# Reordering the position-and-key mixer stage of a macaron block: half-width gate and key matmuls, position sums on TensorE

## The edit

The mixer's operations are put in a new order, and some move between engines.
- The position phases are no longer turned to feature-major. Position values, sines and cosines stay token-major: `position_memory` makes the sum over tokens with a triangular matrix, a matrix of ones and sums of tiles from GpSimd, where VectorE scanned. Two VectorE scans and sixteen turning matmuls go; VectorE gains one sum of the two products. The bias of the position values becomes a matmul with one row.
- VectorE computes turns and angles of the phases between the steps of the norm; gate and key matmuls run in halves of 256 tokens, the first half behind the turn of the first two tiles.
- ScalarE does the gate's Gelu first, then sines and tanhs of positions, gates and keys from one table set (loaded by a Silu of one column), then the branch's Gelu. The absolute value for the key cosine moves to VectorE.
- GpSimd takes the gate weights and the clearing of the selection matrices early; filling them stands behind the root of the gate sums.
- The turn of the linear attention's weights moves behind the key sums; several filler matmuls leave.

```diff
+def tile_sums(n, sums, src):
+    pool.wait_ge(pos_in.sem, pos_in.at(n + 1))
+    pool.tensor_tensor(sums[:, 0, :], src[:, 0:D], src[:, D:2 * D], ALU.add).then_inc(pos_tiles.sem, 1)
+    pool.wait_ge(pos_tiles.sem, pos_tiles.at(2 * n + 1))
+    pool.tensor_tensor(sums[:, 1, :], sums[:, 0, :], src[:, 2 * D:3 * D], ALU.add).then_inc(pos_tiles.sem, 1)
...
 inverse_root("u")
+gate_weights()
+clear_rows(pool, m, zeroed)
+tile_sums(0, sin_sums, sin_in)
+tile_sums(1, cos_sums, cos_in)
+add_norm()
+gate_root()
 pool.wait_ge(v_zero.sem, v_zero.at())
 pool.memset(m.v_wide[:, :, :, DH:DH + 1], 1.0).then_inc(v_one.sem, 1)
-add_norm()
...
 select_rows(pool, m, zeroed, selected)
-key_weight()
...
+def position_inputs():
+    dve.wait_ge(pv_ps.sem, pv_ps.at())
+    for n, (dst, table) in enumerate(((sin_in, m.pos_sin), (cos_in, m.pos_cos))):
+        dve.wait_ge(tables.sem, tables.at(n + 1))
+        dve.tensor_tensor(dst[:, :], pv_bank[:, :], table[:, :], ALU.mult).then_inc(pos_in.sem, 1)
+def gated_values():
+    dve.wait_ge(gate_done.sem, gate_done.at())
+    dve.tensor_scalar(gate_plus[:, :], gate[:, :], 1.0, None, ALU.add).then_inc(gate_plus_done.sem, 1)
...
+    dve.wait_ge(gate_plus_done.sem, gate_plus_done.at())
+    dve.scalar_tensor_tensor(out=kvg[:, :], in0=value_bank[:, :], scalar=m.b_kv[:, 0:1], in1=gate_plus[:, :],
+                             op0=ALU.add, op1=ALU.mult).then_inc(kvg_done.sem, 1)
...
+def position_product(n):
+    dst, table = ((pos_s, m.pos_sin), (pos_c, m.pos_cos))[n]
+    dve.wait_ge(pos_mem_ps.sem, pos_mem_ps.at(n + 1))
+    dve.tensor_tensor(dst[:, :], x_bank[n][:, :], table[:, :], ALU.mult).then_inc(pos_mul.sem, 1)
+def position_sum():
+    dve.wait_ge(pos_mul.sem, pos_mul.at())
+    dve.tensor_tensor(pos_all[:, :, :].rearrange("p t d -> p (t d)"), pos_s[:, :], pos_c[:, :], ALU.add)\
+        .then_inc(pos_all_done.sem, 1)
...
 whole_turns()
-norm_stats("u", x_tile, ffn_ps["a"])
-norm_apply("u", x_tile, u, range(NT))
-angle_parts()
-gate_weights()
+pair_stats("u", 0, x_tile, ffn_ps["a"])
+angle_part(0)
+norm_apply("u", x_tile, u, (0, 1))
+pair_stats("u", 1, x_tile, ffn_ps["a"])
+angle_part(1)
+norm_apply("u", x_tile, u, (2, 3))
+angle_part(2)
+angle_bounds()
 dve.wait_ge(cols_ps.sem, cols_ps.at())
 dve.tensor_copy(m.max_rows[:, :], small_bank[:, 1:2]).then_inc(cols_done.sem, 1)
-position_memory()
+position_inputs()
 gated_values()
-key_retrieval()
+key_size()
+key_input(0)
+key_input(1)
+gate_ones()
+key_memory(0)
+key_memory(1)
+gate_bound()
+key_products()
+position_product(0)
+position_product(1)
+branch_weights()
+position_sum()
+key_weight()
 norm_stats("bl", u_tile, bl_done, blend)
 norm_apply("bl", u_tile, z, range(NT))
 linear_weights()
...
+act.activation(warm[:, 0:1], m.half_pi[:, :], ACT.Gelu)
 turned("a", turn_bank)
 turned("u", turn_bank)
-act.wait_ge(constants.sem, constants.at())
-act.activation(warm[:, 0:1], m.half_pi[:, :], ACT.Sin)
 for c, pair in enumerate(PAIRS):
     act.wait_ge(z_done["u"].sem, z_done["u"].at(2 * c + 2))
     act.activation(m.x[:, pair, :], tile3(x_bank[c][:, 0:HALF], 2), ACT.Copy).then_inc(x1_done.sem, 1)
+act.wait_ge(mixer_loaded.sem, mixer_loaded.at())
+act.wait_ge(gh_ps.sem, gh_ps.at())
+act.activation(gh[:, :], w_bank[:, :], ACT.Gelu, bias=m.b_g1[:, 0:1]).then_inc(gh_done.sem, 1)
+act.activation(warm[:, 1:2], m.half_pi[:, :], ACT.Silu)
 act.wait_ge(angle_done.sem, angle_done.at())
 act.activation(m.pos_sin[:, :], angle[:, 3, :], ACT.Sin).then_inc(tables.sem, 1)
 act.wait_ge(size_done.sem, size_done.at())
 act.activation(m.pos_cos[:, :], size[:, :], ACT.Sin, bias=m.half_pi[:, 0:1], scale=-1.0)\
     .then_inc(tables.sem, 1)
-act.activation(warm[:, 1:2], m.half_pi[:, :], ACT.Gelu)
-act.wait_ge(mixer_loaded.sem, mixer_loaded.at())
-act.wait_ge(gh_ps.sem, gh_ps.at())
-act.activation(gh[:, :], w_bank[:, :], ACT.Gelu, bias=m.b_g1[:, 0:1]).then_inc(gh_done.sem, 1)
-act.wait_ge(kt_ps.sem, kt_ps.at())
-act.activation(kt[:, :], turn_bank[0][:, :], ACT.Tanh, bias=m.b_k[:, 0:1]).then_inc(kt_done.sem, 1)
-act.wait_ge(bh_ps.sem, bh_ps.at())
-act.activation(bh[:, :], x_bank[1][0:D // 2, :], ACT.Gelu, bias=m.b_b1[:, 0:1]).then_inc(bh_done.sem, 1)
 act.wait_ge(gate_w_done.sem, gate_w_done.at())
 act.wait_ge(gate_ps.sem, gate_ps.at())
 act.activation(gate[:, :], turn_bank[1][:, :], ACT.Tanh, bias=m.half_bg2[:, 0:1], scale=0.5)\
     .then_inc(gate_done.sem, 1)
-act.wait_ge(branch_ps.sem, branch_ps.at())
-act.activation(gate_col[:, :], small_bank[:, 0:NT], ACT.Tanh, bias=m.half_bg2[:, 0:1], scale=0.5)\
-    .then_inc(gate_col_done.sem, 1)
-act.activation(branch_col[:, :], small_bank[:, NT:2 * NT], ACT.Tanh, bias=m.half_bb2[:, 0:1], scale=0.5)\
-    .then_inc(branch_done.sem, 1)
+act.wait_ge(kt_ps.sem, kt_ps.at())
+act.activation(kt[:, :], turn_bank[0][:, :], ACT.Tanh, bias=m.b_k[:, 0:1]).then_inc(kt_done.sem, 1)
 act.wait_ge(kt_done.sem, kt_done.at())
-act.activation(kt_size[:, :], kt[:, :], ACT.Abs).then_inc(kabs_done.sem, 1)
 act.activation(m.key_sin[:, 1:S + 1], kt[:, :], ACT.Sin, scale=PI).then_inc(key_done.sem, 1)
 act.wait_ge(kabs_done.sem, kabs_done.at())
 act.activation(m.key_cos[:, 1:S + 1], kt_size[:, :], ACT.Sin, bias=m.half_pi[:, 0:1], scale=-PI)\
     .then_inc(key_done.sem, 1)
-act.wait_ge(pos_ret_ps.sem, pos_ret_ps.at())
+act.wait_ge(gate_col_ps.sem, gate_col_ps.at())
+act.activation(gate_col[:, :], small_bank[:, 0:NT], ACT.Tanh, bias=m.half_bg2[:, 0:1], scale=0.5)\
+    .then_inc(gate_col_done.sem, 1)
+act.wait_ge(bh_ps.sem, bh_ps.at())
+act.activation(bh[:, :], w_bank[0:D // 2, :], ACT.Gelu, bias=m.b_b1[:, 0:1]).then_inc(bh_done.sem, 1)
+act.wait_ge(branch_ps.sem, branch_ps.at())
+act.activation(branch_col[:, :], small_bank[:, NT:2 * NT], ACT.Tanh, bias=m.half_bb2[:, 0:1], scale=0.5)\
+    .then_inc(branch_done.sem, 1)
+act.wait_ge(pos_all_done.sem, pos_all_done.at())
 act.wait_ge(scal_done.sem, scal_done.at())
 for i in range(NT):
-    act.activation(z[:, i, :], pv_bank[:, i * P:(i + 1) * P], ACT.Copy, scale=w0[:, i:i + 1])\
+    act.activation(z[:, i, :], pos_all[:, i, :], ACT.Copy, scale=w0[:, i:i + 1])\
         .then_inc(pw_done.sem, 1)
...
+def cols(c):
+    return slice(c * HALF, (c + 1) * HALF)
+def gate_hidden(c):
+    pe.wait_ge(zt_done["u"].sem, zt_done["u"].at(c + 1))
+    pe.matmul(w_bank[:, cols(c)], m.w_g1[:, 0, :], m.u_t[:, 1 + c * HALF:1 + (c + 1) * HALF],
+              start=True, stop=False)
+    return pe.matmul(w_bank[:, cols(c)], m.w_g1[:, 1, :], m.u_t[:, cols(c)], start=False, stop=True)
+def keys(c):
+    return pe.matmul(turn_bank[0][:, cols(c)], m.w_mk[:, :], m.u_t[:, 1 + c * HALF:1 + (c + 1) * HALF],
+                     start=True, stop=True)
+def position_memory(n, src, sums):
+    where = x_bank[n]
+    pe.wait_ge(x1_done.sem, x1_done.at(n + 1))
+    pe.wait_ge(pos_in.sem, pos_in.at(n + 1))
+    pe.matmul(where[:, :], m.causal[:, :], src[:, :], start=True, stop=False, skip_group_check=True)
+    pe.matmul(where[:, D:2 * D], m.ones[:, :], src[:, 0:D], start=False, stop=False, skip_group_check=True)
+    pe.wait_ge(pos_tiles.sem, pos_tiles.at(2 * n + 2))
+    pe.matmul(where[:, 2 * D:], m.ones[:, :], sums[:, :, :].rearrange("p t d -> p (t d)"),
+              start=False, stop=True, skip_group_check=True).then_inc(pos_mem_ps.sem, 1)
...
-add_rows(x_bank[1], m.x[:, 2:4, :])
 pe.wait_ge(ones_done.sem, ones_done.at())
 pe.wait_ge(tern_loaded.sem, tern_loaded.at())
 add_bias(x_bank[0], m.ffn_row[:, :], half)
 turn("a", z, turn_bank, 0)
-pe.wait_ge(phase_loaded.sem, phase_loaded.at())
-transpose_tiles(pe, phase_bank, phases, m.ident[:, :]).then_inc(phases_ps.sem, 1)
-add_bias(x_bank[1], m.ffn_row[:, :], half)
+add_rows(x_bank[1], m.x[:, 2:4, :])
 turn("a", z, turn_bank, 1)
 pe.wait_ge(weff_done.sem, weff_done.at())
-tokens_by(m.w_eff, "a", x_bank, ffn_ps["a"])
+pair_by(m.w_eff, "a", x_bank, ffn_ps["a"], 0)
+add_bias(x_bank[1], m.ffn_row[:, :], half)
+pair_by(m.w_eff, "a", x_bank, ffn_ps["a"], 1)
 pe.wait_ge(rows_done.sem, rows_done.at())
 pe.wait_ge(delta_done.sem, delta_done.at())
 pe.matmul(small_bank[:, 1:2], max_row[0:1, :, :].rearrange("p h c -> p (h c)"), m.ones[0:1, 0:1],
           start=True, stop=True).then_inc(cols_ps.sem, 1)
+pe.wait_ge(mixer_loaded.sem, mixer_loaded.at())
 turn("u", u, turn_bank, 0)
+pe.matmul(pv_bank[:, :], one, again(m.b_pv_row[:, :], NT), start=True, stop=False, skip_group_check=True)
+gate_hidden(0)
 turn("u", u, turn_bank, 1)
-pe.wait_ge(mixer_loaded.sem, mixer_loaded.at())
-pe.wait_ge(zt_done["u"].sem, zt_done["u"].at())
-pe.matmul(pv_bank[:, :], m.w_pv[:, :], tokens, start=True, stop=True).then_inc(pv_ps.sem, 1)
-pe.matmul(w_bank[:, :], m.w_g1[:, 0, :], tokens, start=True, stop=False)
-pe.matmul(w_bank[:, :], m.w_g1[:, 1, :], shifted, start=False, stop=True).then_inc(gh_ps.sem, 1)
-pe.matmul(turn_bank[0][:, :], m.w_mk[:, :], tokens, start=True, stop=True).then_inc(kt_ps.sem, 1)
-pe.wait_ge(x1_done.sem, x1_done.at())
```

(116 more changed lines are left out.)

97 lines of the change are left out of this document (45 added, 52 removed).

## The computation

```python
x = x + 0.5 * ternary_ffn(layernorm(x))
u = layernorm(x)
pos_cos, pos_sin = cos(pos_phases[:L]), sin(pos_phases[:L])
pos_values = u @ Wpv + bpv
pos_ret = (pos_cos * cumsum(pos_cos * pos_values, 1) + pos_sin * cumsum(pos_sin * pos_values, 1)) / sqrt(D)
key_ph = tanh(u @ Wk + bk) * pi
key_cos, key_sin = cos(key_ph), sin(key_ph)
gh = gelu(concat([u, shift1(u)], -1) @ Wg1 + bg1)
value_gates = sigmoid(gh @ Wg2 + bg2)
v = (u @ Wkv + bkv) * value_gates
kv_ret = key_cos * cumsum(shift1(key_cos) * v, 1) + key_sin * cumsum(shift1(key_sin) * v, 1)
kv_ret = kv_ret / (sqrt(maximum(cumsum(value_gates, 1), 1.0)) * sqrt(D))
bw = softmax(gelu(u @ Wb1 + bb1) @ Wb2 + bb2, -1)
blended = bw[..., 0:1] * pos_ret + bw[..., 1:2] * kv_ret
x = x + u + layernorm(blended, ln_g, ln_b) @ Wo + bo
x = x + 0.5 * ternary_ffn(layernorm(x))
# then: softmax attention, top-2 of 8 experts, linear attention, softmax attention, experts
```

## Baseline

| | us |
|---|---|
| time, median of 3 runs (lowest to highest) | 317.01 (316.76 to 317.30) |
| time of the profiled execution | 316.42 |
| its span (slowest core; cores 312.2 to 314.5) | 314.5 |
| PE / DVE / ACT / POOL busy over the span | 292.3 / 211.7 / 207.4 / 96.2 |
| mixer phase: start to the last write of x | 0 to 48.7 |

### One profiled run, no edit

How to read it: one execution, slowest core, us unless ns; L and a number is a source line. 1 busy time by engine, 2 the same in 40 slices (tenths; PEclk the granted TensorE clock), 3 DMA queues, 4 the chain that set the end, 5 groups by cost and what they waited for, 6 DMA issues and landing times. The chain is left out here.

```text
span 314.5 us, 6747 instructions; the slowest of 8 cores (312.2 to 314.5 us)
## 1 busy us (share of the span) xinstructions
PE 292.3 (93%) x2682; PEld 160.2 (51%) x2682; DVE 211.7 (67%) x493; ACT 207.4 (66%) x379; POOL 96.2 (31%) x145
## 2 busy tenths in 40 slices
PE   5899988889999999999998998889999998999995
PEld 3638744322323454677784755433233254577775
DVE  6696585798887054886665665499898225787564
ACT  2185125588888837999853222578888963999890
POOL 6126236898984012121222041401010001022111
PEclk9997999999999999999999999999999999999999
DMA  4218910000000000000000000000000000000001
GB/s 121 40 32 216 282 38 2 2 0 2 0 3 0 2 2 1 2 0 2 2 0 3 0 2 4 0 0 2 2 1 2 0 3 0 2 0 2 3 2 33
DMA packets 11666, 6.39 MB, mean 20 GB/s; under 512 B 3146, under 2 KB 10612, under 8 KB 11636
## 3 DMA queue, kind: packets, MB, share of 16 engines
q1 hardware_dynamic: 11636, 5.97, 7.5%
HBM read 5.70 MB, written 0.26 MB: 19 GB/s over the span
## 5 line engine op out<-in xcount | busy, mean ns | idle before, releaser
L1075 DVE TENSOR_REDUCE s_mx<-s_raw 128x2 f32<-128x1024 f32 x64 | 75.1, 1220 | 9.9 <-PE s_raw L1257 9.9
L1161 ACT ACTIVATE s_prob<-s_low 128x512 f32<-128x512 f32 x128 | 67.5, 604 | 5.3 <-PE s_low L1290 4.8
L1601 ACT ACTIVATE e_h_hi<-e_hid,m_b 128x512 bf16<-128x512 f32 x64 | 49.4, 772 | 7.3 <-PE e_hid L1629 6.3
L1505 DVE TENSOR_TENSOR e_h_lo<-e_h_full,e_h_hi 128x512 bf16<-128x512 f32 x50 | 34.1, 691 | 26.2 <-ACT e_h_full L1610 25.9
L1610 ACT ACTIVATE e_h_full<-e_hid,m_b 128x512 f32<-128x512 f32 x64 | 49.5, 773 | 0.0
L1644 PE MATMUL e_yps<-m_w_hi,e_h_hi 128*128 128x128 bf16 x232 | 41.6, 219 | 0.0
L1646 PE MATMUL e_yps<-m_w_hi,e_h_lo 128*128 128x128 bf16 x232 | 41.5, 219 | 0.0
L1645 PE MATMUL e_yps<-m_w_lo,e_h_hi 128*128 128x128 bf16 x232 | 41.5, 219 | 0.0
L1290 PE MATMUL s_low<-s_q,s_k 32*128 32x512 bf16 x128 | 38.2, 380 | 2.3 <-ACT s_q L1151 2.2
L1689 POOL TENSOR_TENSOR e_h_lo<-e_h_full,e_h_hi 128x512 bf16<-128x512 f32 x14 | 16.2, 1158 | 70.1 <-ACT e_h_full L1610 70.1
L1310 PE MATMUL s_av<-s_prob,m_v_wide 128*32 128x256 f32 x448 | 35.7, 390 | 0.2
(11 more groups left out here) (379 smaller groups left out, 539.0 us busy)
## 6 DMA issues: line engine op xcount, KB each, us to landing
w_raw<-in_L_ffn_W SPq DMA_DIRECT2D x16, 256.0 KB, 5.9
m_x<-in_L_attn_x SPq DMA_DIRECT2D x1, 256.0 KB, 2.9
mx_phases<-in_L_attn_pos_phases SPq DMA_DIRECT2D x1, 256.0 KB, 3.6
out_x<-m_x SPq DMA_DIRECT2D x1, 256.0 KB, 2.5
m_w_g<-in_L_attn_Wg SPq DMA_DIRECT2D x1, 128.0 KB, 3.1
mx_w_raw<-in_L_ffn_weight SPq DMA_DIRECT2D x1, 64.0 KB, 2.6
m_w_pv<-in_L_attn_Wpv SPq DMA_DIRECT2D x1, 64.0 KB, 3.3
m_w_mk<-in_L_attn_Wk SPq DMA_DIRECT2D x1, 64.0 KB, 3.0
```

The source lines that it names most:

```text
L1075: dve.tensor_reduce(mx[:, i, h:h + 2], raw[raw_turn(m) % 2][:, :, :], AX.X, ALU.max, negate=True)\
L1161: act.activation(prob[:, prob_slot(g, i) + first + place, :], low[low_turn(m, place) % 3][:, :], ACT.Exp)\
L1505: dve.tensor_tensor(h_lo[:, e % SETS, c, :], h_full[:, c, :], h_hi[:, e % SETS, c, :], ALU.subtract)\
L1601: act.activation(h_hi[:, e % SETS, c, :], hid[n % 4][:, :], ACT.Gelu_apprx_tanh, bias=m.b1[:, e, c:c + 1])
```

## On the chip

The kernel now needs 0.89% more time.

The changed kernel takes 319.60 us (median of 8 runs, 318.12 to 320.76) against 316.76 us (8 runs): 1.0089 times the time before, 95% interval 1.0072 to 1.0107. It is slower by 0.9%. The forecast was 314.2 us.

A forecast was written before the change was run, and what follows sets the result against it. The first blend on VectorE, held up by TensorE, was taken as the bound: key matmul ending at 20.8 plus 14.5 us gives 35.3 instead of 38.14, so 317.0 - 2.8 = 314.2 us, range 312.2 to 317.0.

The forecast's parts named there:

- The first part ends sooner: Start of the mixer: first two u tiles about 2 us sooner in pairs, key matmul ending at 20.8 instead of 22.3 us.
- TensorE runs nearly without a gap from there: TensorE from the key matmul's end at 20.8 us: almost no idle time up to the blend.
- TensorE's work from the key matmul to the end of the key turns adds up to 14.5 us: TensorE ahead of the blend: 5.0 + 4.6 position memories + 2.1 + 0.7 fillers + 2.1 key turns; blend at 35.3.
- That is 2.8 us before 38.14: First blend on VectorE: 35.3 against 38.14 us in the kernel before, a gain of 2.8 us.
- What follows the blend stays as it is: Behind the first blend: norm, output matmul and second feed-forward unchanged.
- The clock falls again, about 319.8 us: TensorE's position memories and turns: 4.6 + 1.0 us doubled, 5.6 - 2.8, about 319.8 us; slower as a whole 0.10.
- GpSimd's late filling of the selection matrices may delay the norm's roots: GpSimd just before the norm's roots: filling the selection matrices there as a smaller danger, some tenths.

## Review

### Why the prediction was wrong: the clock, a wait left out, and a starting point from a slowed core

The forecast was 2.8 us faster (314.2 us); the changed kernel is 2.8 us slower (319.60 against 316.76 us, ratio 1.0089, 1.0072 to 1.0107).

**Main cause.** TensorE runs at half its clock for longer. A core of the kernel before spends 3.0 us at 1.2 GHz, a core of the changed kernel 10.2 us. At full clock the two are level: 311.9 us before (16 cores), 312.3 us changed (only 3 cores, but 23 cores of the changed kernel with fillers in its wait give 312.2 us). The first fall follows a new wait of 2.17 us, in which TensorE stands idle for the gate sums. With nine filler matmuls put into that wait and nothing else changed, no core fell there, the mean half clock went from 10.2 to 4.2 us, and the time from 319.6 to 317.5 us, 1.0027 times that of the kernel before, measured beside it (interval 1.0000 to 1.0054). That is about 70% of the loss. The rival, that the new full-width float32 sums pull the clock down by their own load, is refuted by the same run: with them in place and more work added the clock rose. Idling is not the only way to a fall: with the residual rows moved into the wait, TensorE was busy by the profile from 19 us up to a fall at 29 to 31 us on four of eight cores.

Point by point:

- *The first part ends sooner, key matmul at 20.8 instead of 22.3 us.* Right, and better: it ended at 18.8 us on the slowest core and at 19.7 to 20.3 on the others, as the first pair of u tiles was ready at 12.7 us, where it had been 14.2.
- *TensorE runs nearly without a gap from there.* Wrong. It waited 1.92 to 2.17 us on each of the eight cores. The gate sums stand on VectorE behind the two key inputs, and these took 0.94 and 1.67 us, not 0.68 each, beside GpSimd's base sum of 1.71 us. With that sum moved away the second one took 0.69 us and the wait fell to 0.81 us on the same core. The Trainium skill, "SBUF — State Buffer", section "SBUF: two separate sides", says that VectorE with two inputs in SBUF and a GpSimd operation that reads SBUF exclude each other through a shared port pair; these rows agree: by themselves, in the kernel before, the three operations take 0.69, 0.68 and 1.26 us, 2.63 together, and side by side they fill 24.28 to 26.89 us, 2.61.
- *TensorE's work from the key matmul to the end of the key turns adds up to 14.5 us, so the blend starts at 35.3.* The sum was too long by about as much as the missing wait was worth, so that the start came out near by luck. With the wait filled the blend starts at 34.3 to 35.2 us on the five cores without an earlier fall; but on core 2 of that run the work runs from 20.88 to 34.97 us, and 1.94 us of it are the fillers (27.06 to 29.00), which leaves 12.15 us. The two position memories had been counted at 1152 columns each and 4.6 us in all; their matmuls have 512 + 128 + 256 = 896 columns and took 3.31 us (25.44 to 27.06 and 29.86 to 31.55). Most of the rest is that durations were added up: a matmul of 512 columns is recorded with 1.02 us, but the next one starts 0.86 us behind it (21.84, 22.70).
- *That is 2.8 us before 38.14.* Wrong, and this is where the forecast gain came from. 38.14 us came from a core whose clock had been at 0.50 around 29 us; cores of the kernel before without a fall by then start at 35.5 to 36.1 us (one at 37.4). The gain at full clock was about 1 us, not 2.8.
- *What follows the blend stays as it is.* Wrong by 1.2 us. Residual rows and output bias (0.60, 0.69, 0.70 and 0.69 us) had stood ahead of the key turns and now stand behind them, where TensorE is waited for. The rows show it. VectorE, first blend and last write of x, kernel before, core 6 (clock undisturbed there), then the changed kernel with fillers in the wait, core 2 (full clock):

```profile
35.51 0.61 DVE L625 SCALAR_TENSOR_TENSOR mx_u<-mx_bank,mx_w1g,mx_z 128x128 f32<-128x128 f32 x2 [1.90 <-issue]
...
45.66 0.42 DVE L663 TENSOR_TENSOR m_x<-mx_bank,m_x 128x256 f32<-128x256 f32 x1 [0.32 <-PE mx_bank L757]
```
```profile
35.24 0.61 DVE L668 SCALAR_TENSOR_TENSOR mx_u<-mx_bank,mx_w1g,mx_z 128x128 f32<-128x128 f32 x2 [0.73 <-PE mx_bank L916]
...
46.58 0.42 DVE L722 TENSOR_TENSOR m_x<-mx_bank,m_x 128x256 f32<-128x256 f32 x1 [0.32 <-PE mx_bank L812]
```
  10.15 us became 11.34. With the rows and the bias put ahead of the key turns again it was 10.15 us on a core at full clock there. About 1 us won ahead of the blend and 1.2 us lost behind it are the level spans at full clock.
- *The clock falls again, about 319.8 us, as the strongest way to slower, with 0.10 for slower as a whole.* The mechanism came true, and the chance was far too low; that the time came out so near is partly luck. The way to 319.8 doubled both position memories and half of the key turns. On the slowest core of the changed kernel the 512 columns of the first memory took 1.12 us, at full clock, and only those of the second 2.05, and on five of the eight cores each half of the key turns took 1.05 us, at full clock too. Instead a second fall came behind the blend, which was not in the prediction: on core 5 first blend to last write of x took 13.22 us (36.19 to 49.41), 1.9 more than at full clock. The reasons to give it more stood in the change: 12 fillers in the mixer where there had been 21, and more steps in which TensorE depends on VectorE. The Trainium skill, "TensorE: Matmul & The Clock Gate", section "What's actually happening", says that the clock is set by how busy TensorE has been recently, and that activity releases the throttle; the run with fillers agrees.
- *GpSimd's late filling of the selection matrices may delay the norm's roots.* It did not: on the slowest core it ended at 33.9 us, and the first root started at 39.7.

**How a core's loss becomes the kernel's.** The spans of eight cores spread by 2.3 us before and by 4.2 us in the changed kernel (slowest less fastest, mean over runs), and the slowest sets the time. With the residual rows moved into the wait, cores that kept a clock of 0.995 took 311.0 us, 2.6 less than before at that clock, and the kernel took 320.1 us, because other cores of the same runs took about 318. With five fillers between these rows it took 317.4 us, 1.0018 times the kernel before (1.0000 to 1.0036). In the changed kernel itself the slowest core loses its time in the mixer. In the variants it is not the mixer alone: the slowest core of five of the six profiled executions is one whose clock fell again at 174 to 178 us, in the linear attention, for about 3 us of its span.

**What stays open.** With the wait filled the slowest core is still 0.9 us above that of the kernel before (315.5 against 314.6, mean over runs). In its profiled execution that core (315.7 us) is the one with the fall at 176 us, and no other is above 312.6, so there the remainder does not lie in the mixer; why the fall comes in a phase that the change does not touch, and why falls come between 13 and 20 us on three of the eight cores, was not tried. Nor is it settled whether the second stretch, from 38 us, came from the missing fillers or followed from the first: seven fillers put back there removed it on all cores, and nine in the wait, ahead of it, on all but two. A cure without fillers was not tried either: on the slowest core the column that the gate sums are made from was ready at 25.3 us, and VectorE took it up at 26.8, behind the second key input.

### What to carry to other kernels

When a new order takes fillers or real work from TensorE, or makes it wait for another engine, write down where it will idle or do only small matmuls, and price a fall of the clock there on the slowest of the cores, not on one. Take the starting point of a sum from a core whose granted clock was full up to that point, and look at all cores first. Work that is moved from in front of a wait to behind it is not free because it was hidden before: check who is waited for at its new place. Add up the distances between starts, and not the durations, of matmuls that follow one another, and count the columns of each from the code.

### What the runs showed of the hardware

- A core's clock falls at different times on different cores of the same execution. In the kernel before, two cores were at 0.50 between 26 and 32 us and the other six between 40 and 48, each for some 3 us, and all show the same mean clock of 0.995. What a fall costs depends on the work it meets: the spans were 314.1 and 314.5 us on the two, 312.2 to 312.9 on five of the six, and 314.3 on the sixth, whose blend was late (37.4 us) before its clock fell.
- TensorE can be busy by the profile right up to a fall. In the run with residual rows in the wait it shows no idle time between 19 us and a fall at 29 to 31 us on four cores; in the run with five 512-column bf16 fillers (1.25 us) among these rows no core fell there.
- One more fall in a late phase cost about 3 us of a core's span: 269.0 against 265.9 us from the end of the mixer to the end of the kernel, in the same execution.
- In the first 18 us matmuls take about double their later time although the record shows a granted clock of 1.00 there: the one-row bias over 512 columns took 2.07 us on six cores of the changed kernel, 1.78 on core 1 and 1.16 on core 2. On that stretch speed has to be read from the durations; why the record differs is not shown. Cores 1 and 2, the two that were fast early, were also the two whose recorded clock fell early, at 13.0 and 13.9 us.
- A VectorE sum of two operands in SBUF took 1.67 us beside a GpSimd sum that reads SBUF, and 0.69 us with that sum moved away.
